# Spread stage: the shifts along H on the free axis, then four transposes a channel, and one layout for all three convolving directions

**Trace summary.** One profiled execution on the slowest core, in us unless ns is written; L12 is line 12 of the kernel. 1 busy time (PEld: TensorE's weight loads), 2 busy tenths in 40 slices (PEclk: granted clock), 3 DMA queues, 4 the chain that ended last, 5 costly groups with the idle time before them and its releaser, 6 DMA issues. The chain is left out here.

```text
span 6346.6 us, 131027 instructions
## 1 busy us (share of the span) xinstructions
PE 5083.0 (80%) x47166; PEld 3296.2 (52%) x47166; DVE 4318.6 (68%) x9746; ACT 3662.3 (58%) x6942; POOL 1158.8 (18%) x1068
## 2 busy tenths in 40 slices
PE   7887886538968885799969997407999999948887
PEld 4664664224533332599969995104555555523332
DVE  7896897884359897622223446697777777758896
ACT  5675775555547774522243224456767676746774
POOL 2332332053200002400000000131211111121110
PEclk9998998858989997699989999758999999979999
DMA  1111112333348885200000124237666666537777
GB/s 33 38 32 32 35 38 74 79 94 85 107 146 277 281 284 169 79 0 0 0 0 0 57 102 128 70 98 99 81 83 83 82 83 81 68 115 244 249 245 225
DMA packets 794230, 646.32 MB, mean 102 GB/s; under 512 B 496551, under 2 KB 644199, under 8 KB 793779
## 3 DMA queue, kind: packets, MB, share of 16 engines
q1 hardware_dynamic: 792755, 639.06, 40.6%
q0 software_dynamic: 1024, 1.05, 0.1%
HBM read 549.78 MB, written 90.20 MB: 101 GB/s over the span
## 5 line engine op out<-in xcount | busy, mean ns | idle before, releaser
L2357 PE MATMUL sw_pC<-sw_row,sw_wc 128*128 128x128 f32 x10160 | 1158.9, 274 | 56.2 <-DVE sw_row L2232 54.9
L2357 PEld LDWEIGHTS sw_pC<-sw_row,sw_wc 128*128 128x128 f32 x10160 | 1147.7, 191 | 58.2 <-DVE sw_row L2232 55.5
L2791 PE MATMUL sp_pC<-sp_work,sp_bands 64*64 64x512 f32 (+11 forms) x14592 | 985.5, 428 | 43.4 <-issue 43.4
L2220 DVE SCALAR_TENSOR_TENSOR sw_row<-sw_pC,sw_y 128x128 f32<-128x128 f32 x1016 | 337.5, 332 | 792.1 <-PE sw_pC L2357 792.1
L2791 PEld LDWEIGHTS sp_pC<-sp_work,sp_bands 64*64 64x64 f32 x14592 | 600.3, 133 | 431.8 <-issue 363.8
L2730 ACT ACTIVATE sp_pC<-sp_pC,sp_par 128x512 f32<-128x512 f32 x832 | 598.4, 741 | 369.9 <-PE sp_pC L2791 346.7
L1771 DVE TENSOR_TENSOR t_z<-t_z,t_ht 128x1024 f32<-128x1024 f32 x512 | 630.1, 1273 | 72.9 <-DMA t_z<-gate_rows 71.5
L2289 ACT ACTIVATE sw_y<-sw_row 128x128 f32 (+1 forms) x762 | 265.3, 348 | 592.8 <-DVE sw_row L2220 592.8
L1934 PE MATMUL t_pO<-t_z,t_ew 128*64 128x512 f32 x2048 | 521.0, 626 | 107.4 <-DVE t_z L1771 104.2
L2687 DVE TENSOR_TENSOR sp_work<-sp_work,sp_pC 128x512 f32<-128x512 f32 x512 | 350.9, 687 | 169.1 <-ACT sp_pC L2730 168.6
L307 POOL TENSOR_TENSOR wa_sc<-wa_sc,wa_sm 128x1024 f32<-128x1024 f32 x128 | 243.6, 1903 | 679.4 <-DVE wa_sm L396 679.4
(11 more groups left out here) (380 smaller groups left out, 9823.1 us busy)
## 6 DMA issues: line engine op xcount, KB each, us to landing
t_z<-gate_rows SPq DMA_DIRECT2D x512, 512.0 KB, 8.5
sp_bands<-windows SPq DMA_DIRECT2D x128, 512.0 KB
c_spent<-tokens SPq DMA_DIRECT2D x128, 256.0 KB, 2.7
cb_xs<-tokens SPq DMA_DIRECT2D x128, 256.0 KB, 2.9
wa_xs<-in_x SPq DMA_DIRECT2D x64, 256.0 KB, 3.0
tokens<-wa_xt SPq DMA_DIRECT2D x128, 128.0 KB, 1.9
tokens<-cb_h SPq DMA_DIRECT2D x64, 256.0 KB, 3.0
t_xs<-tokens SPq DMA_DIRECT2D x32, 512.0 KB, 11.3
```

The costliest lines, as they stand in the source:

```text
L2220: dve.scalar_tensor_tensor(row[par][c][:, :, PAD:PAD + P2], pC[c][:, 0:2 * P2].rearrange("p (b w) -> p b w", b=2), 0.0, line(sweep, c, i), ...
L2357: ins = pe.matmul(pC[c][:, 0:2 * P2], wc[:, sweep, m, :], row[1 - par][c][:, :, m:m + P2], start=(m == 0), stop=(m == 4))
L2791: ins = pe.matmul(out[halves[to], :, low * lo:low * hi], band[halves[k], (NV * g + j) % BANDS, q, AT[k][tap], :], v[halves[k], :, low * at ...
```

**Old kernel.**

- time, median of 3: 6353.69 us (6352.34 to 6356.31)
- span of the profiled execution: 6346.6 us
- TensorE matmul busy: 5083.0 us, 80%
- VectorE busy: 4318.6 us, 68%
- ScalarE busy: 3662.3 us, 58%
- GpSimd busy: 1158.8 us, 18%
- mean granted TensorE clock: 0.911

**Computes.**

```python
dirs = [(w_d, bn_d, 1, +1, 2), (w_u, bn_u, 2, -1, 2), (w_r, bn_r, 4, +1, 3), (w_l, bn_l, 8, -1, 3)]
for w, bn, dil, sign, axis in dirs:          # down: 1x1 kernel; up, right, left: 3x3, dilated by dil
    dim = H if axis == 2 else W
    for i in range(4):
        shift = dim // 2 ** (4 - i)
        idx = (np.arange(dim) + sign * shift) % dim
        xs = x[:, :, idx, :] if axis == 2 else x[:, :, :, idx]
        x = x + 2.0 * relu(_aspp(xs, w[i], bn[i], dil))
# _aspp: depthwise convolution per channel, scale and bias of a batch norm, relu
```

**Change tried.** The shifts along H ("down") no longer use TensorE. The normalised image is stored with W on the partitions and, on the free axis, the even rows and then the odd rows, so that a shift is a rotation of 64 elements. ScalarE writes the activated, shifted channel into one of two buffers `rel`, in two pieces; VectorE (first group) or GpSimd (all later groups) adds it to the channel in place. The steps of the next group stand between the convolution steps of the current one. Four 128x128 transposes then turn a channel into PSUM, and a VectorE copy brings it to SBUF with H on the partitions. All convolutions have the even rows in one half and the odd rows in the other, for every direction: no tap crosses the halves, there are no rounds, and the adds move nothing. The last add writes to `passes`. Band loads have 3 windows a channel where they had 4, and token loads come in pieces of 256 B where they had 512 B.

```diff
-            def put_back(g, q):                     # GpSimd
-                ...
+            def add_down(n):                        # GpSimd, and VectorE for the first group
+                c, i = by_column(n)
+                pool.wait_ge(down_relu[n % 2], n // 2 + 1)
+                v = channel(c // NC, c % NC)
+                pool.tensor_tensor(v, v, rel[:, n % 2, :], ALU.add).then_inc(down_added[n % 2], 1)
...
+                for j in range(NV):
+                    v = NV * g + j + BANDS - 1
+                    if v < NV * GROUPS:
+                        turn_over(v)
+                    for q in range(NC):
+                        if g + 1 < GROUPS:
+                            for k in after_slot(NC * j + q):
+                                add_down(DOWN * (g + 1) + k)
...
+            def after_slot(k):
+                return [n for n in range(DOWN) if 11 * n // 4 == k]
...
+            def add(g, j, q):                       # VectorE
+                dve.wait_ge(relu_ready[q], NV * g + j + 1)
+                old, new = x[:, q, :], x[:, q, :] if j < NV - 1 else channel(g, q)
+                if swapped(q):
                     for here in range(2):
+                        ins = dve.tensor_tensor(new[halves[here], :], old[halves[here], :], pC[q][halves[1 - here], :], ALU.add)
+                else:
+                    ins = dve.tensor_tensor(new, old, pC[q][:, :], ALU.add)
+                ins.then_inc(x_ready[q], 1)
...
+            def relu_down(n):                       # ScalarE
+                c, i = by_column(n)
+                s = SHIFTS[i] // 2
+                old, new = (v.rearrange("p (a r) -> p a r", r=R) for v in (channel(c // NC, c % NC), rel[:, n % 2, :]))
+                if n >= 2:
+                    act.wait_ge(down_added[n % 2], n // 2)
+                kw = dict(bias=par[:, c, BI + i:BI + i + 1], scale=par[:, c, SC + i:SC + i + 1])
+                act.activation(new[:, :, 0:R - s], old[:, :, s:R], ACT.Relu, **kw)
+                act.activation(new[:, :, R - s:R], old[:, :, 0:s], ACT.Relu, **kw).then_inc(down_relu[n % 2], 1)
...
-                for i in range(IT):                 # TensorE
-                    for q in range(NC):
-                        if ITS * g + i > 0:
-                            pe.wait_ge(x_ready[q], ITS * g + i)
-                        pe.matmul(pC[q][:, :], roll[:, i, :], x_before(g, i, q), start=True,
-                                  stop=True).then_inc(conv_ready[q], 2)
-                for i in range(IT, ITS):
-                    for pair in (0, 2):
-                        for r in range(3):
-                            for p in (pair, pair + 1):
-                                one_round(g, i, p, r)
+            def turn(g, q):
+                pe.wait_ge(down_added[q % 2], IT * NC // 2 * g + IT * (q // 2 + 1))
+                if g > 0:
+                    pe.wait_ge(x_ready[q], ADDS * g)
+                for b in range(B):
+                    ins = pe.transpose(pC[q][:, W * b:W * b + W], y[:, NC * g + q, b, :], ident[:, :])
+                ins.then_inc(turned, 1)
+
+            def conv(g, j, pair):
+                v = NV * g + j
+                pe.wait_ge(band_ready, v + 1)
                 for q in (2 * pair, 2 * pair + 1):
+                    pe.wait_ge(x_ready[q], ADDS * g + j + 1)
+                for kw in (1, 0, 2):
+                    parts = spans(j, kw)
+                    for n, (lo, hi, at) in enumerate(parts):
+                        for q in (2 * pair, 2 * pair + 1):
+                            src = x[:, q, :].rearrange("p (b w) -> p b w", b=B)
+                            out = pC[q][:, :].rearrange("p (b w) -> p b w", b=B)
+                            for k in range(2):
+                                to = 1 - k if swapped(q) else k
+                                ins = pe.matmul(out[halves[to], :, lo:hi], band[halves[k], v % BANDS, q, 2 - kw, :],
+                                                src[halves[k], :, at:at + hi - lo], start=(kw == 1 and n == 0),
+                                                stop=(kw == 2 and n == len(parts) - 1), skip_group_check=True)
+                                if kw == 2 and n == len(parts) - 1:
+                                    ins.then_inc(conv_ready[q], 1)
...
             for g in range(GROUPS):
+                for j in range(NV):
+                    for pair in range(NC // 2):
+                        if g == 0 and j == 0:
+                            continue
+                        if g > 0 and j == 0 and pair == 0:
+                            for q in range(2, NC):
+                                turn(g, q)
+                        conv(g, j, pair)
+                        if j == NV - 1 and pair == NC // 2 - 2 and g + 1 < GROUPS:
+                            for q in range(2):
+                                turn(g + 1, q)
```

More of the change, by code:

```diff
@@ L2393, in stage_spread @@
     TS = 8
-    NT = W // TS
+    NT = H // TS
     NV = 3 * IT
@@ L2401, in stage_spread @@
     SC, BI, NP = 0, 4 * IT, 8 * IT
-    ITS = 4 * IT
     GROUPS = C // NC
+    DOWN = NC * IT
+    ADDS = NV + 1
     with ExitStack() as ctx:
         a = Arena(nc, ctx, "sp")
+        ident = a.sb("ident", [128, 128])
         eps = a.sb("eps", [128, 2])
         par = a.sb("par", [128, C, NP])
[L2408 to L2411, removed]
+        work = a.sb("work", [128, 10 * 512])
+        bands = a.sb("bands", [128, (LOADS + BANDS) * NC * 3 * R])
         taps = a.sb("taps", [C, 3, IT, 9])
@@ L2417, in stage_spread @@
         sq = work[:, 4096:5120].rearrange("p (n t c) -> p n t c", n=2, t=TS)
[L2418 to L2421, removed]
+        x = work[:, 0:NC * 512].rearrange("p (k n) -> p k n", k=NC)
+        rel = work[:, NC * 512:].rearrange("p (k n) -> p k n", k=2)
+        hankel = bands[:, 0:LOADS * NC * 3 * R].rearrange("p (s n) -> p s n", s=LOADS)
+        band = bands[:, LOADS * NC * 3 * R:].rearrange("p (s q k m) -> p s q k m", s=BANDS, q=NC, k=3)
+        vs = bands[0:C, 0:3 * IT * 3 * 2 * R].rearrange("c (d i k m) -> c d i k m", d=3, i=IT, k=3)
         raw = y[:, :, :, :].rearrange("p c b w -> p (c b w)")
@@ L2448, in stage_spread @@
         band_ready = a.sem("band_ready")
-        y_done = a.sem("y_done")
+        down_relu = [a.sem(f"down_relu{i}") for i in range(2)]
+        down_added = [a.sem(f"down_added{i}") for i in range(2)]
+        turned = a.sem("turned")
         x_ready = [a.sem(f"x_ready{i}") for i in range(NC)]
@@ L2452, in stage_spread, with columns, by_column, swapped @@
         relu_ready = [a.sem(f"relu_ready{i}") for i in range(NC)]
-        round_done = [a.sem(f"round_done{i}") for i in range(NC // 2)]
         block = ctx.enter_context(nc.Block())
[L2456 to L2465, removed]
+        def columns(b, t, s):
+            v = y[:, :, bass.ds(b, 1), bass.ds(t * (TS // 2) + R * s, TS // 2)]
+            return v.rearrange("p c a r -> p (a r) c")
         def channel(g, q):
             return y[:, NC * g + q, :, :].rearrange("p b w -> p (b w)")
[L2470 to L2484, removed]
+        def by_column(n):
+            g, k = n // DOWN, n % DOWN
+            return NC * g + 2 * (k // (2 * IT)) + k % 2, k % (2 * IT) // 2
+        def after_slot(k):
+            return [n for n in range(DOWN) if 11 * n // 4 == k]
+        def swapped(q):
+            return q % 2 == 1
         def row_parts(j):
@@ L2494, in loads_before, with spans @@
             return 16 * sum(2 * len(row_parts(k)) for k in range(j) if k % LOADS == slot)
[L2496 to L2504, removed]
+        def spans(j, kw):
+            step = (kw - 1) * (2, 4, 8)[j // IT]
+            s = (0, SHIFTS[j % IT], -SHIFTS[j % IT])[j // IT]
+            lo, hi = max(0, -step), min(W, W - step)
+            turn = (step + s) % W
+            cut = W - turn if turn else W
             parts = [(p, e) for p, e in ((lo, min(hi, cut)), (max(lo, cut), hi)) if p < e]
-            return [(p, e, (p + turn) % n) for p, e in parts]
+            return [(p, e, (p + turn) % W) for p, e in parts]
         halves = (slice(0, R), slice(R, 128))
@@ L2525, in _ @@
                     sp.wait_ge(centered, B * t + b + 1)
-                    for q in range(2):
-                        sp.dma_start(xs[halves[q], b, :, :].rearrange("p (i w) c -> p i (w c)", w=2),
-                                     tokens(b, t, q)).then_inc(x_in[b], 16)
+                    sp.dma_start(xs[:, b, :, :], tok[bass.ds(b * S + t * (TS * W), TS * W), :].rearrange(
+                        "(j w) c -> w j c", j=TS)).then_inc(x_in[b], 16)
             def load_band(g, j):
@@ L2554, in _ @@
             pool.memset(eps[:, 1:2], EPS_BN)
[L2555 to L2566, removed]
+            pool.memset(bands[0:C, 0:3 * IT * 3 * 2 * R], 0.0).then_inc(vs_clear, 1)
+            eye(pool, link, ident[:, :])
             pool.sem_inc(const_ready, 1)
@@ L2581, in _, with turn_over @@
             pipelined(pool, NT, [(center, 3)])
```

(163 more changed lines are left out.)

18 lines of the change are left out of this document (4 added, 14 removed).

**After the run.** New time over old: 0.9667, so faster.

The kernel takes 6140.86 us (6136.2 to 6143.18) where it took 6353.01 us in the same comparison: 212 us less, ratio 0.9667, 95% interval 0.9654 to 0.968.

The account below looks back on a forecast made before the run. TensorE was taken as the limit: 1043 us of matmul time + 26 + 28 + 20 = 1117 us for the part, 145 us less than 1262. Kernel forecast 6210 us, 6165 to 6265 in 8 of 10 cases.

Parts of the forecast that it names:

- TensorE is the limit and stays it: Shift-and-convolve part of the spread stage: TensorE busy 1208 of 1262 us, VectorE 929 us, ScalarE 883 us.
- rolls against transposes: TensorE in the shift-and-convolve part: 256 roll matmuls of 225 us go, 256 transposes of 38 us replace them.
- the shifts fit under the convolutions: Next group's H shifts: ScalarE 101 us, GpSimd 81 us, VectorE 105 us, all under the group's 130 us of TensorE.
- the time not hidden: Shift-and-convolve part: 26 us for the first group's shifts, 28 us at group ends, 20 us of small waits.
- small waits: Shift-and-convolve part: 20 us of unhidden waits added to the part's time.
- the group end: Between groups of channels: a hole of about 4 us at each of seven group ends, 28 us.
- the convolutions: Same columns, 512 more records: up to 34 us, partly paid back as no round waits for another; 20 us counted.
- The forecast's 1262 us: Time of the shift-and-convolve part before the change, from which the forecast 1117 us were taken.
- The feared contention: GpSimd's and VectorE's adds hold each other up on SBUF: part 1320 us, kernel about 6415 us; chance of slower 0.05.

**Why the prediction was right in direction and too small.**

**The main cause.** The shifts along H left TensorE, the engine that sets the end: 225.3 us of roll matmuls gave way to 34.7 us of transposes. With the rolls left out of the kernel before, and GpSimd's group end put in an order that doesn't make TensorE wait, the kernel took 6134.6 us where it had taken 6352.9 us, 218 us less. (With the rolls left out and nothing else changed it took 6184.2 us, 163 us less: TensorE then waited 39 us for GpSimd at the group ends, a wait that the rolls had covered, and ran at half its clock for some us behind each hole.) The second cause is the lattice changes: with their adds moving nothing the kernel before took 6301.7 us where it had taken 6347.3 us, and TensorE's idle time in the convolutions fell from 43.4 to 0.7 us. Against that stand the transposes, 10.5 us more ahead of the first matmul, some 15 us of new idle time and 5 us more convolution; for it, 8.5 us at the end, as the next stage no longer waits for GpSimd's copy back.

**Right: TensorE is the limit and stays it.** Busy 1208 of 1262 us before, 1023 of 1039 us after.

**Right: rolls against transposes.** Forecast 225 us against 38 us, 34.7 us measured.

**Right: the shifts fit under the convolutions.** In 130 us of one group ScalarE is busy 102 us, VectorE 106 us and GpSimd 58 us; forecast were 101, 105 and 81. Two sizes in it were off and cancelled or didn't matter: a shift's two activations take 1.18 us by their records (776 + 401 ns for the smallest shift), which overlap a little, and not 0.95, and GpSimd's add takes 1.275 us and not the 1.98 us read from another stage's add. That the hiding is what pays was shown by running the shifts behind the convolutions: 6416.8 us, slower than before.

**Wrong: the time not hidden.** The prediction put 26 us for the first group, 28 us for seven group ends and 20 us for small waits, 74 us. Measured: 10.5 us ahead of the first transpose and 10.1 us of waits behind it, 20.6 us together (with the shifts left out altogether the kernel took 6120.3 us, 17 to 21 us less, so most of it is theirs); seven holes of 0.76 us, 5.3 us; small waits next to nothing. That is 26 us, 48 us too much forecast. The step that failed most is the group end: no row stood behind its 4 us, which are about the length of the last pair's chain (from the end of its convolution to its last add 3.0 us, 4466.81 to 4469.77). But TensorE has the transposes of channels 2 to 6 to do in that time, and channels 0 and 1 were turned ahead of the last pair's convolution. The small waits had no row behind them either. The only waits that the rows did show, 43.4 us, all stood at the lattice changes, which the change removes; I never asked where they stood, and put new ones in their place.

**Mis-sized: the convolutions.** Forecast were 20 us more for 512 more records, from a mean of 67 ns a record. Measured: 5.2 us more than before, and 990.7 us against the 979.1 us of the run without lattice changes, so at most 12 us for the 512 records, 23 ns each. The mean belongs to records whose columns fill the time; the added ones are splits that add no columns. The forecast also took something off because no round waits for another; no round did, as with the lattice changes gone and the rounds kept TensorE idled 0.7 us. 15 us too much forecast.

With 3 us for the transposes the steps that missed make 48 + 15 + 3 = 66 us, and 145 + 66 = 211 us, next to the 212 us measured.

That this closes so well is partly luck. The forecast's 1262 us are a window 10 us longer than the stretch of 1251.8 us in which TensorE does this work, and its sum for after has no such edge, so it counts 10 us as saved that nothing in it saves. The kernel did save 9.7 us that no term named: the 8.5 us of the copy back, and 1.2 us outside the stretch.

**The feared contention did not come.** A kernel over 6353 us would have needed GpSimd's and VectorE's adds to slow each other by half. With GpSimd's 224 adds and with the shifts left out, VectorE's adds of 64x512 take 686 ns and those of 128x512 take 688 ns. GpSimd's own adds took 1275 ns beside the convolutions and 1264 ns with the shifts moved behind them. VectorE reads one operand of these adds from PSUM. The Trainium skill (SBUF — State Buffer, "SBUF: two separate sides") says that GpSimd and VectorE block each other on the port pair they share when VectorE's instruction is in a two-port mode, or has two inputs in SBUF while GpSimd's reads SBUF. By that rule these adds run free, and the two runs agree.

**What the rounds cost: nothing seen.** A kernel with neither rolls nor lattice changes, but with rounds and crossing taps, took 6083.3 us; the kernel after without its shifts took 6120.3 us, 37 us more (from two comparisons, so good to some 6 us), with 34.6 us of transposes in it. Its convolutions were busy 986.0 us with the rounds, those of the other 989.0 us without. Fewer windows a channel in the band loads weren't tried by themselves; no wait of TensorE for a load shows in either kernel.

**What to carry to other kernels.**

Where one engine sets the end, sum what the change takes off it, and then look up every hole that its row shows and find the place of each: a change that removes the place removes the hole. Don't add waits "for safety": place each new one in the engine's own order and ask what work it still has at that moment. And work that is taken off the limit pays only if it runs beside it: the same shifts cost nothing between the convolutions and 276 us behind them.

**What the runs showed of the hardware.**

- A hole of 5.6 us in TensorE's work costs more than itself: the granted clock was 0.50 (1.2 GHz) in the first 4 us behind it, 0.89 in the next 5 us and 1.00 (2.4 GHz) after them, and a step of 10.4 us took 12.6 us. Holes of 1.1 to 1.8 us in the kernel before left the granted clock at 1.00. The Trainium skill (TensorE: Matmul & The Clock Gate, Part 1) gives the same two levels, 1.2 GHz after idle time and 2.4 GHz when busy; this trace agrees.
- Four 64x64 tiles at once: 14592 records of 428 ns mean are done in 985.5 us of busy time, 6.3 at a time by the records' own durations (their ends are modelled). 512 more records without more columns cost 12 us at most.
- Splitting an add of 128x512 in two of 64x512 doubles its time (687 ns against 2 x 686), and pieces of 64x256 take 0.42 us, not half: the partitions left unused are lost, and by an estimate from 686 ns at 512 columns and 420 ns at 256 each piece has a fixed part of some 0.15 us.
